# Weight rounding moved between VectorE and GpSimd, later statistics moved behind chunk 0, and the last attention group re-ordered

## The chip, the cores and the metric

The kernel runs on one core of a Trainium2 chip. The metric is the time of one launch in microseconds (us), the median over runs. Engines are written as in the profile: PE is TensorE's matmul stream (PEld its weight loads), DVE is VectorE, ACT is ScalarE, POOL is GpSimd, SP is SyncE, whose queue issues all DMAs.

## What is computed

The input `x` is (4, 1024, 128) in float32. It is normalised over its last axis; the result feeds a 16-head attention (head size 8) and a feed-forward block whose weights and activations are rounded to a 4-bit grid in blocks of 16. The output adds both to `x`:

```
xn = layernorm(x)
att = softmax((xn Wq + bq)(xn Wk + bk)^T / sqrt(8)) (xn Wv + bv)      # per head, T = 1024
a   = att Wout^T + bout
h   = silu(q4(xn) q4(w_gate)^T) * (q4(xn) q4(w_up)^T)                 # 352 wide
f   = q4(h) q4(w_down)^T
out = x + a + f
q4(v): per block of 16, scale = max|v| / 6; v / scale goes to the nearest of 0, .5, 1, 1.5, 2, 3, 4, 6; times scale
```

## The kernel before

Every engine has its own program, written out in order; semaphores tie them together. There is no planner: each engine executes its list in the order of the code.

**Front stage.** The 32 token tiles of 128 are handled in 8 chunks of 4 tiles. VectorE takes the layer-norm statistics (`statistics(i)`, 8 tiles each; `variances`, `inverse_deviations`, split into the `early` 8 tiles and the `later` 24). ScalarE takes the square root (`deviations`), writes the normalised rows (`normalised(c)`) and copies transposed rows out of PSUM (`xn_turned`, `xq_turned`). The weights of the feed-forward block lie in one tile `w_nat`: gate and up in columns 0 to 767, down in columns 768 to 1119. They are rounded once: VectorE makes the block scales and the two `tensor_scalar` steps (`binades`, `round_offset`), GpSimd the scaling, the addition, the subtraction and the scaling back, each 1120 columns wide. PE then transposes nine pieces (`turn_weights`), and ScalarE copies each (`weights_turned`). Per chunk, VectorE rounds the rows (`scales_x`, `offset_x`, `round_x`, `restore_x`), splits queries and keys into three bf16 parts (`remainders`, `third_parts`), and multiplies silu(gate) by up (`gate(c, k)`). SP writes the parts to DRAM as stacks and reads them back.

**Groups.** The 16 groups G hold 4 heads of one batch each. A group has `STEPS` = 16 steps of two halves of 8. Per step PE computes four score tiles into a ring of three PSUM banks (`scores`; entry `e`, `bank[e % 3]`), ScalarE takes the exponential of each (L871), and one step later PE multiplies the exponentials by the values (`weigh`, in two parts of 256 columns). Beside this PE computes the row scores of a half-group ahead (`row_scores`, `LEAD` = 12 steps ahead) and VectorE takes the maximum of each 1024-wide row tile (L683, `maxima`); GpSimd and SP turn the maxima into rows of the query stack (`max_parts`, `max_rows`). `ORDER` = (1, 3, 0, 2) says which of the four heads a score entry takes; an odd number reads partitions 64 and up of the stacks, an even one partitions 0 and up. Four `ffn_job`s per group, in steps 4 to 7, do the down projection. GpSimd rounds the hidden values of one chunk of rows per two groups (`scale_h`, `round_h`, `restore_h`), VectorE the rest (`rounding_share`).

**Before group 0** PE runs 12 steps of row scores alone, VectorE the maxima.

**Last group.** No row scores follow, so from step 4 on only scores, exponentials and `weigh` are left. There PE also does the output projection: `PROJ_STEPS` names seven steps, each of which projects one chunk of 4 tiles (two tiles per half-step). SP loads the attention output of batches 0 to 2 (`load_batch`), VectorE divides by the softmax sums (`normalise`) and adds the residual (`add_residual`). The softmax sums of the last group are spread by a matmul (`spread_denominators`). Chunk 7 is projected after the last step.

## Time and profile before

| | value |
|---|---|
| median of 3 runs | 809.69 us (808.08 to 809.86) |
| the profiled execution | 809.05 us, of which the profile's span is 807.3 us |
| PE busy | 744.5 us (92%) |
| DVE busy | 739.8 us (92%) |
| ACT busy | 650.6 us (81%) |
| POOL busy | 170.5 us (21%) |
| front stage, by the timeline | 0 to about 114 us |
| row scores and maxima alone | about 114 to 143 us |
| groups | about 143 to 796 us |
| end | 796 to 807.3 us |

A row of the timeline reads: start in us, duration in us, engine, line, operation, written tile <- read tiles with shapes, count, and in brackets the idle time of the engine before it with what ended it. A row with a count merges consecutive instructions of one kind; its duration is from the first start to the last end. fp32 matmuls are recorded as two instructions each (transposes as one), so `weigh` of one part counts eight.

### The profile page before, as it was taken

To read this page: it belongs to the slowest core of one execution; us is meant where nothing else is said; L and a number is where in the kernel's file an instruction comes from. 1 tells how busy PE (TensorE), PEld (TensorE's weight loads), DVE (VectorE), ACT (ScalarE), POOL (GpSimd) and SP (SyncE) were. 2 spreads that over 40 slices of the span, in tenths; PEclk is the share of its full clock that TensorE was granted. 3 is DMA by queue.
4 is the path that set the end of the run, shared out by engine and by line. 5 is a ranking of instruction groups with operands and counts; after the bars stand their busy time and mean duration, and the time that the engine had idled before them with its cause. 6 is when DMAs were issued, how large, how long until landed. Compare 5 with 4: busy or idle time off the path is not lost.

```text
span 807.3 us, 17008 instructions
## 1 busy us (share of the span) xinstructions
PE 744.5 (92%) x6815; PEld 244.2 (30%) x6815; DVE 739.8 (92%) x862; ACT 650.6 (81%) x1254; POOL 170.5 (21%) x227
## 2 busy tenths in 40 slices
PE   2688868999999999999999999999999999999996
PEld 1355531222222222222222222222222223232343
DVE  7898989999999999999999999999999999999453
ACT  2576730799999999999899989998999899989862
POOL 4200014021512151215121512151215121510100
PEclk9699985799999999999999999999999999999997
DMA  5145430202020202020202020202020202020451
GB/s 150 46 137 192 162 129 6 38 15 56 18 56 17 55 18 57 17 56 17 56 17 56 18 55 18 56 17 57 17 57 19 55 19 54 28 46 17 122 144 53
DMA packets 53039, 44.87 MB, mean 56 GB/s; under 512 B 20048, under 2 KB 41824, under 8 KB 52960
## 3 DMA queue, kind: packets, MB, share of 16 engines
q1 hardware_dynamic: 52960, 43.78, 22.1%
q8 instruction: 54, 0.88, 0.4%
q14 instruction: 25, 0.20, 0.1%
HBM read 20.14 MB, written 23.58 MB: 54 GB/s over the span
## 4 chain that ended last, share of the span: by engine, by line
DVE 57%; PE 36%; SPq 2%; issue 2%; DMA 2%; ACT 1%; ACTq 0%
DVE mx L683 47%; PE obank L1057 13%; PE mxbank L993 12%; PE bank L1022 3%; PE bank L1040 3%; DVE amax_h L608 2%; SPq L277 2%; PE mxbank L1085 1%; DMA stacks_dram<-qk_p 1%; PE bank L1037 1%; PE mxbank L959 1%; PE mxbank L961 1%; DVE stats L492 1%; DVE amax_h L617 1%; DVE late L581 1%
## 5 line engine op out<-in xcount | busy, mean ns | idle before, releaser
L871 ACT ACTIVATE probs<-bank 128x512 f32<-128x512 f32 x1024 | 552.3, 599 | 70.0 <-PE bank L1022 57.1
L683 DVE TENSOR_REDUCE mx<-mxbank 128x1 f32<-128x1024 f32 x512 | 591.0, 1211 | 16.4 <-PE mxbank L993 16.4
L993 PE MATMUL mxbank<-kst,qst 48*128 48x512 bf16 x1024 | 319.1, 393 | 21.1 <-DVE mx L683 18.2
L1057 PE MATMUL obank<-probs,v_g 128*32 128x256 f32 x4096 | 321.0, 391 | 0.0
L1022 PE MATMUL bank<-qst,kst 51*128 51x512 bf16 x1024 | 317.1, 384 | 0.7 <-ACT probs L871 0.7
L1057 PEld LDWEIGHTS obank<-probs,v_g 128*32 128x32 f32 x4096 | 84.2, 108 | 195.9 <-issue 117.3
L993 PEld LDWEIGHTS mxbank<-kst,qst 48*128 48x128 bf16 x1024 | 57.2, 94 | 235.0 <-DVE mx L683 178.0
L1022 PEld LDWEIGHTS bank<-qst,kst 51*128 51x128 bf16 x1024 | 60.2, 94 | 27.0 <-ACT probs L871 25.4
L451 POOL TENSOR_TENSOR mrow<-mxT,zero 128x32 bf16<-128x32 f32 x32 | 8.1, 252 | 245.3 <-DVE mxT L691 245.3
L221 POOL TENSOR_TENSOR late<-h_all,amax_h 128x1408 f32<-128x1408 f32 x8 | 20.7, 2588 | 143.6 <-DVE amax_h L622 143.6
L415 POOL TENSOR_TENSOR late<-late 128x1408 f32<-128x1408 f32 x8 | 25.4, 3170 | 60.0 <-DVE late L228 60.0
L443 POOL COPY v_g<-v_all 128x288 f32<-128x288 f32 x16 | 7.3, 453 | 111.4 <-PE obank L1057 111.4
L959 PE MATMUL mxbank<-wguT,late 128*128 128x352 f32 x64 | 26.4, 495 | 4.5 <-ACT late L828 3.0
L1040 PE MATMUL bank<-wdT,wguT 128*128 128x128 f32 (+1 forms) x192 | 29.9, 292 | 0.0
L834 ACT ACTIVATE probs<-mxbank 128x352 f32<-128x352 f32 x32 | 14.1, 460 | 19.4 <-PE mxbank L961 19.4
L1040 PEld LDWEIGHTS bank<-wdT,wguT 128*128 128x128 f32 (+1 forms) x192 | 23.8, 190 | 13.2 <-ACT probs L871 13.2
L417 POOL TENSOR_TENSOR late<-late 128x1408 f32<-128x1408 f32 x8 | 25.4, 3174 | 0.6
L961 PE MATMUL mxbank<-wguT,late 128*128 128x352 f32 x64 | 25.0, 472 | 0.0
L596 DVE TENSOR_TENSOR h_all<-probs,mxbank 128x352 f32<-128x352 f32 x32 | 15.9, 516 | 9.8 <-ACT probs L834 9.8
L882 ACT ACTIVATE ffn<-bank 128x128 f32<-128x128 f32 x32 | 8.9, 278 | 18.6 <-PE bank L1040 18.6
L889 ACT ACTIVATE o_e<-obank 128x512 f32<-128x512 f32 x32 | 19.3, 603 | 2.1 <-PE obank L1057 2.1
L221 POOL TENSOR_TENSOR hq<-late,amax_h 128x1408 f32<-128x1408 f32 x8 | 20.7, 2589 | 0.1
(106 smaller groups left out, 439.7 us busy)
## 6 DMA issues: line engine op xcount, KB each, us to landing
stacks_dram<-qk_p SPq DMA_DIRECT2D x96, 128.0 KB
o_dram<-o_e SPq DMA_DIRECT2D x30, 256.0 KB, 2.1
qst<-stacks_dram SPq DMA_DIRECT2D x32, 192.0 KB, 3.9
kst<-stacks_dram SPq DMA_DIRECT2D x32, 192.0 KB, 4.6
x_all<-in_x SPq DMA_DIRECT2D x4, 512.0 KB, 5.4
out_y<-h_all SPq DMA_DIRECT2D x8, 256.0 KB, 3.4
rowmax_dram<-mrow SPq DMA_DIRECT2D x96, 8.0 KB
late<-o_dram SPq DMA_DIRECT2D x3, 512.0 KB, 4.9
```

Source lines behind the costliest of these rows:

```text
L221: return engine.tensor_tensor(blocks(dst), blocks(src), scale.unsqueeze(2).to_broadcast([P, n, BLOCK]), ALU.mult)
L415: nc.gpsimd.tensor_tensor(h_a, h_a, h_b, ALU.add).then_inc(h_step, 1)
L417: nc.gpsimd.tensor_tensor(h_a, h_a, h_b, ALU.subtract).then_inc(h_step, 1)
L683: nc.vector.tensor_reduce(mx[:, half, col:col + 1], mxbank[n % 2][:, :], AX_X, ALU.max).then_inc(max_read, 1)
L871: nc.scalar.activation(probs[:, slot(G, s), ORDER[j], :], bank[e % 3][:, :], ACT.Exp, scale=SCALE).then_inc(probs_ready, 1)
L889: nc.scalar.activation(o_e[:, half, :], obank[:, :], ACT.Copy).then_inc(o_evac, 1)
L959: nc.tensor.matmul(mxbank[k % 2][:, 0:FF], xqT[:, c % 2, k * P:(k + 1) * P], wguT[:, 0, 0:FF], start=True, stop=True)
L961: nc.tensor.matmul(mxbank[k % 2][:, 512:512 + FF], xqT[:, c % 2, k * P:(k + 1) * P], wguT[:, 1, 0:FF], start=True, stop=True).then_inc(gat ...
L993: m = nc.tensor.matmul(mxbank[n % 2][:, s * 512:(s + 1) * 512], qst[64 * p:64 * p + KROWS, par, half, i, t * P:(t + 1) * P], kst[64 * p:64 ...
L1022: nc.tensor.matmul(bank[e % 3][:, :], kst[64 * p:64 * p + SROWS, par, st // CT, i, st % CT * P:(st % CT + 1) * P], qst[64 * p:64 * p + SRO ...
L1040: m = nc.tensor.matmul(dst[:, 0:P], hqT[0:rows, j * P:(j + 1) * P], wdT[0:rows, j, :], start=(j == 0), stop=(j == 2))
L1057: m = nc.tensor.matmul(obank[32 * k:32 * k + 32, cols], v_g[:, par, st, k, :], probs[:, slot(G, s), k, cols], start=(st == 0 and part == 0 ...
```

## The change

Four edits are made together.

1. **Gate and up weights.** All steps of their rounding go to VectorE, 768 columns wide, directly behind the early statistics. Only six pieces are turned in the front stage. The down weights' scaling, addition, subtraction and scaling back stay on GpSimd (352 columns wide), but now behind the last `gate`, beside the first maxima of group 0; VectorE's two steps of them (`down_offset`) stand behind the first four maxima. PE turns the three down pieces (`turn_down`) between the row scores and group 0, and ScalarE copies them (`down_turned`) in front of group 0's exponentials. Scales of the weights get a tile of their own, `amax_w`.
2. **Later statistics.** Statistics 1 to 3 and the later variances go behind `remainders(0)`; ScalarE's square root goes behind `xn_turned(1)`, in front of the first silu; the later inverse deviations behind `scales_x(1)`.
3. **Last group.** From step 5 (`LATE`) a step is done by `late_step`: two scores, `weigh` in one piece of 512 columns, two scores, then the projection in units of two tiles by the table `UNITS`. The ring has four banks there, and the heads are taken in `LATE_ORDER` = (1, 0, 3, 2). The last unit of chunk 6 stands behind the last `weigh`.
4. **Loads and stores.** `load_batch(0)` and `load_batch(1)` are issued in groups 7 and 11, `load_batch(2)` where batch 0's was; `h_a` and `h_b` move to other columns of `late`. The result tile has eight places instead of two, and `add_residual` no longer waits for a store.

```diff
-PROJ_STEPS = (7, 8, 10, 11, 12, 13, 15)
+LATE = STEPS - LEAD + 1
+LATE_ORDER = (1, 0, 3, 2)
+UNITS = {5: 1, 6: 1, 7: 1, 8: 2, 9: 2, 10: 1, 11: 1, 12: 1, 13: 1, 14: 1, 15: 1}
...
-WSTEPS, XSTEPS, HSTEPS = 4, 9, 7
+WSTEPS, XSTEPS, HSTEPS = 9, 9, 7
...
-        res = carve("h_all", 2, CT * P)
+        res = carve("h_all", CHUNKS, CT * P)
...
+        amax_w = sb("amax_w", [P, 4, WN // BLOCK], F32)
...
-        h_a = late[:, 0, 0:2, :].rearrange("p b t -> p (b t)")[:, 0:CT * FF]
-        h_b = late[:, 0, 2:4, :].rearrange("p b t -> p (b t)")[:, 0:CT * FF]
+        h_a = late[:, 0, 2:4, :].rearrange("p b t -> p (b t)")[:, 0:CT * FF]
+        h_b = late[:, 1, 2:4, :].rearrange("p b t -> p (b t)")[:, 0:CT * FF]
...
-        out_ready, out_done = sem("out_ready"), [sem(f"out_done{half}") for half in range(2)]
+        out_ready, out_done = sem("out_ready"), sem("out_done")
+        def ring(G, e):
+            at = e - entry(LATE, 0)
+            if G < GROUPS - 1 or at < 0:
+                return bank[e % 3]
+            if at % 4 == 3:
+                return mxbank[1][:, 512:1024]
+            return bank[(entry(LATE, 0) + at % 4) % 3]
+        def order(G, s):
+            return LATE_ORDER if G == GROUPS - 1 and s >= LATE else ORDER
...
-                             res[:, half, :].rearrange("p (n c) -> p n c", n=CT)).then_inc(out_done[half], 16)
+                             res[:, c, :].rearrange("p (n c) -> p n c", n=CT)).then_inc(out_done, 16)
...
-                    load_batch(0)
+                    load_batch(B - 2)
...
-                if last:
-                    for b in range(1, B - 1):
-                        load_batch(b)
-                elif not first:
+                if not first and not last:
...
+                if G % GB == GB - 1 and GB < G < GROUPS - 1:
+                    b = G // GB - 1
+                    sp.wait_ge(rden_out, (b + 1) * (GB * 16))
+                    load_batch(b)
...
-            for half in range(2):
-                sp.wait_ge(out_done[half], 16 * B)
+            sp.wait_ge(out_done, 16 * CHUNKS)
...
-            pool.wait_ge(w_scales, 1)
-            times_scale(nc.gpsimd, w_a, w_nat, amax_h[:, 3, 0:WN // BLOCK], WN // BLOCK).then_inc(w_scaled, 1)
-            pool.wait_ge(w_binades, 1)
-            nc.gpsimd.tensor_tensor(w_a, w_a, w_b, ALU.add).then_inc(w_rounded, 1)
-            pool.wait_ge(w_rounded, 1)
-            nc.gpsimd.tensor_tensor(w_a, w_a, w_b, ALU.subtract).then_inc(w_rounded, 1)
-            pool.wait_ge(w_rounded, 2)
-            times_scale(nc.gpsimd, w_nat, w_a, amax_h[:, 1, 0:WN // BLOCK], WN // BLOCK).then_inc(wq_ready, 1)
...
+            down, downs = slice(6 * P, WN), slice(6 * P // BLOCK, WN // BLOCK)
+            def scale_down():
+                pool.wait_ge(gated, CHUNKS * CT)
+                times_scale(nc.gpsimd, w_a[:, down], w_nat[:, down], amax_w[:, 3, downs], FF // BLOCK).then_inc(w_scaled, 1)
+            def round_down():
+                pool.wait_ge(w_binades, 1)
+                nc.gpsimd.tensor_tensor(w_a[:, down], w_a[:, down], w_b[:, down], ALU.add).then_inc(w_rounded, 1)
+                pool.wait_ge(w_rounded, 1)
+                nc.gpsimd.tensor_tensor(w_a[:, down], w_a[:, down], w_b[:, down], ALU.subtract).then_inc(w_rounded, 1)
+                pool.wait_ge(w_rounded, 2)
+                times_scale(nc.gpsimd, w_nat[:, down], w_a[:, down], amax_w[:, 1, downs], FF // BLOCK).then_inc(wd_ready, 1)
...
+            scale_down()
...
+            round_down()
...
+            gu, gus = slice(0, 6 * P), 6 * P // BLOCK
...
-            block_scales(dve, w_nat, WN // BLOCK, amax_h, 0, w_scales)
+            nc.vector.tensor_reduce(amax_w[:, 0, :], blocks(w_nat), AX_X, ALU.max, apply_absolute_value=True).then_inc(quant_step, 1)
...
-            dve.wait_ge(x_in[1], 48)
-            statistics(1)
-            dve.wait_ge(w_scaled, 1)
-            binades(w_a, w_b).then_inc(quant_step, 1)
+            dve.wait_ge(quant_step, 1)
+            nc.vector.tensor_scalar(amax_w[:, 1, :], amax_w[:, 0, :], 1.0 / 6.0, 1e-12, ALU.mult, ALU.max).then_inc(quant_step, 1)
+            dve.wait_ge(quant_step, 2)
+            nc.vector.reciprocal(amax_w[:, 2, :], amax_w[:, 1, :]).then_inc(quant_step, 1)
+            dve.wait_ge(quant_step, 3)
+            nc.vector.tensor_scalar(amax_w[:, 3, :], amax_w[:, 2, :], 1.0 - 2.0 ** -23, None, ALU.mult).then_inc(quant_step, 1)
+            dve.wait_ge(quant_step, 4)
+            times_scale(nc.vector, w_a[:, gu], w_nat[:, gu], amax_w[:, 3, 0:gus], gus).then_inc(quant_step, 1)
+            dve.wait_ge(quant_step, 5)
+            binades(w_a[:, gu], w_b[:, gu]).then_inc(quant_step, 1)
+            dve.wait_ge(quant_step, 6)
+            round_offset(w_b[:, gu]).then_inc(quant_step, 1)
+            dve.wait_ge(quant_step, 7)
+            nc.vector.tensor_tensor(w_a[:, gu], w_a[:, gu], w_b[:, gu], ALU.add).then_inc(quant_step, 1)
+            dve.wait_ge(quant_step, 8)
+            nc.vector.tensor_tensor(w_a[:, gu], w_a[:, gu], w_b[:, gu], ALU.subtract).then_inc(quant_step, 1)
...
-            round_offset(w_b).then_inc(w_binades, 1)
-            for i in range(2, 4):
-                statistics(i)
-            variances(later, 6, 1)
+            times_scale(nc.vector, w_nat[:, gu], w_a[:, gu], amax_w[:, 1, 0:gus], gus).then_inc(wq_ready, 1)
+            def down_offset():
+                down = slice(6 * P, WN)
+                dve.wait_ge(w_scaled, 1)
+                binades(w_a[:, down], w_b[:, down]).then_inc(wd_binades, 1)
+                dve.wait_ge(wd_binades, 1)
+                round_offset(w_b[:, down]).then_inc(w_binades, 1)
...
+                if c == 0:
+                    inverse_deviations(later, 1)
...
-                    remainders(c + 1)
+                    if c >= 0:
+                        remainders(c + 1)
...
-                    inverse_deviations(later, 1)
+                    remainders(0)
+                    dve.wait_ge(x_in[1], 48)
+                    for i in range(1, 4):
+                        statistics(i)
+                    variances(later, 6, 1)
...
+            down_offset()
...
-                wait(dve, out_done[c % 2], c // 2 * 16)
-                nc.vector.tensor_tensor(res[:, c % 2, :].rearrange("p (n c) -> p n c", n=CT),
+                nc.vector.tensor_tensor(res[:, c, :].rearrange("p (n c) -> p n c", n=CT),
...
-            for b in range(B - 1):
+            for b in range(B - 2):
...
+                    normalise(B - 2, P)
+                if c == CHUNKS - 4:
...
-                if c == CHUNKS - 4:
...
-                for i in range(9):
+                for i in range(6):
...
-                    rows = P
-                    if i < 6:
-                        rows = FT[i % 3][1]
-                        dst, kp = wguT[:, i // 3, FT[i % 3][0]:FT[i % 3][0] + rows], P
-                    else:
-                        kp = FT[i - 6][1]
-                        dst = wdT[0:kp, i - 6, :]
-                    nc.scalar.activation(dst, mxbank[i % 2][0:kp, 0:rows], ACT.Copy).then_inc(wt_copied, 1)
+                    f0, rows = FT[i % 3]
+                    nc.scalar.activation(wguT[:, i // 3, f0:f0 + rows], mxbank[i % 2][:, 0:rows], ACT.Copy).then_inc(wt_copied, 1)
+            def down_turned():
+                act.wait_ge(wt_ready, 7)
+                for i, (f0, rows) in enumerate(FT):
+                    m = nc.scalar.activation(wdT[0:rows, i, :], obank[0:rows, (i + 1) * P:(i + 2) * P], ACT.Copy)
+                m.then_inc(wt_copied, 1)
...
-            deviations(slice(8, TILES), 1)
...
+                if c == 0:
+                    deviations(slice(8, TILES), 1)
...
-                    nc.scalar.activation(probs[:, slot(G, s), ORDER[j], :], bank[e % 3][:, :], ACT.Exp,
+                    nc.scalar.activation(probs[:, slot(G, s), order(G, s)[j], :], ring(G, e)[:, :], ACT.Exp,
...
+            down_turned()
...
-                for i in range(9):
+                for i in range(6):
...
-                    if i < 6:
-                        rows = FT[i % 3][1]
-                        nc.tensor.transpose(mxbank[i % 2][:, 0:rows], w_nat[0:rows, i * P:(i + 1) * P],
-                                            ident[0:rows, 0:rows]).then_inc(wt_ready, 1)
-                    else:
-                        f0, kp = FT[i - 6]
-                        nc.tensor.transpose(mxbank[i % 2][0:kp, 0:P], w_nat[:, 6 * P + f0:6 * P + f0 + kp],
-                                            ident[:, :]).then_inc(wt_ready, 1)
-                pe.wait_ge(wt_copied, 9)
+                    rows = FT[i % 3][1]
+                    nc.tensor.transpose(mxbank[i % 2][:, 0:rows], w_nat[0:rows, i * P:(i + 1) * P],
+                                        ident[0:rows, 0:rows]).then_inc(wt_ready, 1)
+                pe.wait_ge(wt_copied, 6)
+            def turn_down():
+                pe.wait_ge(wd_ready, 1)
+                pe.wait_ge(bias_folded, 1)
+                for i, (f0, rows) in enumerate(FT):
+                    m = nc.tensor.transpose(obank[0:rows, (i + 1) * P:(i + 2) * P],
+                                            w_nat[:, 6 * P + f0:6 * P + f0 + rows], ident[:, :])
+                m.then_inc(wt_ready, 1)
...
-                wait(pe, probs_ready, G * ENTRIES + (e - (1, 1, 4)[e] if e < 3 else e - 2))
+                at = e - entry(LATE, 0)
+                if G == GROUPS - 1 and at == 3:
+                    pe.wait_ge(max_read, GROUPS * 32)
+                elif G == GROUPS - 1 and at > 3:
+                    pe.wait_ge(probs_ready, G * ENTRIES + e - 3)
+                else:
+                    wait(pe, probs_ready, G * ENTRIES + (e - (1, 1, 4)[e] if e < 3 else e - 2))
...
-                    p, i = ORDER[j] % 2, ORDER[j] // 2
-                    nc.tensor.matmul(bank[e % 3][:, :],
+                    p, i = order(G, s)[j] % 2, order(G, s)[j] // 2
+                    nc.tensor.matmul(ring(G, e)[:, :],
...
-                dst = bank[e % 3]
+                dst = ring(G, e)
...
-            def weigh(G, par, s, part):
+            def weigh(G, par, s, part, whole=False):
...
-                        pe.wait_ge(bias_folded, 1)
+                        pe.wait_ge(wt_copied, 7)
...
-                cols = slice(part * 256, (part + 1) * 256)
+                cols = slice(0, 512) if whole else slice(part * 256, (part + 1) * 256)
...
-                if part == 1:
+                if part == 1 or whole:
...
+            def project_units(s):
+                done = sum(UNITS[t] for t in UNITS if t < s)
+                for u in range(done, done + UNITS[s]):
+                    project(u // 2, (u % 2 * 2, u % 2 * 2 + 1))
+            def late_step(G, par, s):
+                if s == BT + 2:
+                    spread_denominators(0)
+                scores(G, par, s, (0, 1))
+                if s % BT == 1:
+                    scores(G, par, s, (2, 3))
+                    project_units(s)
+                    weigh(G, par, s - 1, 0, whole=True)
+                else:
+                    weigh(G, par, s - 1, 0, whole=True)
+                    scores(G, par, s, (2, 3))
+                    project_units(s)
...
-                    if last and s == BT + 2:
-                        spread_denominators(0)
...
-                    for part in range(2):
+                    if last and s >= LATE:
+                        late_step(G, par, s)
+                    for part in range(0 if last and s >= LATE else 2):
...
-                        if last and s in PROJ_STEPS:
-                            project(PROJ_STEPS.index(s), (2 * part, 2 * part + 1))
...
-                    for part in range(2):
-                        weigh(G, par, STEPS - 1, part)
+                    weigh(G, par, STEPS - 1, 0, whole=True)
+                    project(CHUNKS - 2, (2, 3))
...
+            turn_down()
...
```

## Rows read from the trace of the kernel before

**Rows 1.** The page, part 4: shares of the chain that ended last, by line.

```profile
DVE mx L683 47%; PE obank L1057 13%; PE mxbank L993 12%; PE bank L1022 3%; PE bank L1040 3%; DVE amax_h L608 2%; SPq L277 2%; PE mxbank L1085 1%; DMA stacks_dram<-qk_p 1%; PE bank L1037 1%; PE mxbank L959 1%; PE mxbank L961 1%; DVE stats L492 1%; DVE amax_h L617 1%; DVE late L581 1%
```

**Rows 2.** The timeline of the first 50 us, VectorE: start, duration, operation, idle before.

```profile
10.07 2.06 DVE L517 TENSOR_TENSOR rstd<-rstd 128x8 f32<-128x8 f32 x1
...
14.96 0.74 DVE L228 TENSOR_SCALAR probs<-probs 128x1120 f32<-128x1120 f32 x1
...
18.84 2.19 DVE L500 TENSOR_TENSOR mv<-stats 128x24 f32<-128x24 f32 x1
...
21.28 1.97 DVE L504 TENSOR_SCALAR mean<-mv 128x24 f32<-128x24 f32 x1
...
23.26 1.77 DVE L506 TENSOR_SCALAR mv<-mv 128x24 f32<-128x24 f32 x1
...
28.37 0.69 DVE L567 TENSOR_TENSOR probs<-probs 128x512 f32<-128x512 f32 x1
...
36.83 0.52 DVE L596 TENSOR_TENSOR h_all<-probs,mxbank 128x352 f32<-128x352 f32 x1 [1.42 <-ACT probs L834]
...
38.74 0.52 DVE L596 TENSOR_TENSOR h_all<-probs,mxbank 128x352 f32<-128x352 f32 x1 [1.39 <-ACT probs L834]
```

**Rows 3.** The same timeline, GpSimd.

```profile
18.42 2.56 POOL L395 TENSOR_TENSOR probs<-probs 128x1120 f32<-128x1120 f32 x1
```

**Rows 4.** The same timeline, ScalarE and TensorE.

```profile
21.81 1.64 ACT L793 ACTIVATE late<-x_all,rstd 128x128 f32<-128x128 f32 x4
...
33.58 1.54 PE L959 MATMUL mxbank<-wguT,late 128*128 128x352 f32 x2
...
34.40 1.28 ACT L834 ACT_TABLE_LOAD   x1
```

**Rows 5.** Windows of TensorE: stretch, its length, busy (count), granted clock, DMA share, GB/s.

```profile
145.00:150.00 5.00, 4.66 (x30) 0.50 0.01 2
...
150.00:155.00 5.00, 5.00 (x56) 0.97 0.00 0
```

**Rows 6.** The timeline between the front stage and the first group, by engine.

```profile
113.46 1.28 ACT L871 ACT_TABLE_LOAD   x1
...
144.02 2.13 ACT L871 ACTIVATE probs<-bank 128x512 f32<-128x512 f32 x4 [29.27 <-PE bank L1022]
...
120.52 14.10 DVE L683 TENSOR_REDUCE mx<-mxbank 128x1 f32<-128x1024 f32 x12
...
150.58 4.62 DVE L683 TENSOR_REDUCE mx<-mxbank 128x1 f32<-128x1024 f32 x4 [1.47 <-PE mxbank L993]
...
151.05 0.39 PE L993 MATMUL mxbank<-kst,qst 48*128 48x512 bf16 x1
...
151.05 0.39 PE L1022 MATMUL bank<-qst,kst 51*128 51x512 bf16 x1
...
151.59 0.64 PE L1057 MATMUL obank<-probs,v_g 128*32 128x256 f32 x8
...
28.19 0.45 PE L922 MATMUL mxbank<-ident,probs 128*96 128x128 f32 x1 [0.15 <-ACT wdT L780]
```

**Rows 7.** The timeline of the last group and the end, TensorE.

```profile
757.03 0.60 PE L1022 MATMUL bank<-qst,kst 51*128 51x512 bf16 x2
...
772.23 1.07 PE L1057 MATMUL obank<-probs,v_g 128*32 128x256 f32 x16
...
782.44 0.64 PE L1057 MATMUL obank<-probs,v_g 128*32 128x256 f32 x8
...
783.01 0.60 PE L1022 MATMUL bank<-qst,kst 51*128 51x512 bf16 x2
...
783.54 0.71 PE L1085 MATMUL mxbank<-woutT,late 128*128 128x128 f32 x4
...
784.19 0.64 PE L1057 MATMUL obank<-probs,v_g 128*32 128x256 f32 x8
...
794.27 1.50 PE L1057 MATMUL obank<-probs,v_g 128*32 128x256 f32 x24
```

9 lines of the change are left out of this document (4 added, 5 removed).

## The prediction

> **What bounds the kernel now.** I read the shares of the page first: DVE and PE are both busy 92% of the span. The chain that ended last says where each decides: maxima on VectorE 47%, `weigh` and row scores on PE 13% and 12% [rows 1]. That is the body of the groups, and the change leaves it as it is. What it touches are three places, so I read the timeline of each: the front stage, the passage into group 0, and the last group.
>
> In the front stage the chain runs through VectorE, and the reader should look for durations that don't fit the size. An operation on 8 columns takes 2.06 us and three on 24 columns take 2.19, 1.97 and 1.77 [rows 2]; four operations so small should take a fraction of that. The second ends at 21.03 with a GpSimd operation that ran from 18.42 to 20.98 [rows 3]. GpSimd's weight rounding thus stretches VectorE. Later VectorE idles 1.42 and 1.39 us ahead of the first two gates [rows 2]. In the passage VectorE is back to back (12 maxima in 14.10 us, 1.175 each), then waits 1.47 us for PE, which works at a granted clock of 0.50, the 1.2 GHz level, until 150 [rows 5, 6]. In the last group PE has no gap: start to start, `weigh` of one part takes 0.57 us (782.44 to 783.01), two scores 0.53 (to 783.54), two tiles of projection 0.65 (to 784.19) [rows 7]. A step without projection is thus 2 x 1.10 = 2.2 us of PE, and its four exponentials are 2.13 [rows 6].
>
> **Front stage.** Taken away on VectorE: the stretches, 1.9 + 2.0 + 1.8 + 1.7 = 7.4 us, as no GpSimd operation of size is left beside it (the memset of `v_g` now comes ahead of the statistics); two 1120-wide `tensor_scalar` operations, 1.4 us by the second one's 0.74 [rows 2]. Added: four two-operand operations on 768 columns and two `tensor_scalar` ones. From 0.69 us at 512 and 0.52 at 352 columns [rows 2] the slope is 1.06 ns per column, so 768 cost 0.96; the two others lie between 0.74 x 768/1120 = 0.51 and 0.74, I take 0.57. With five waits of 0.03 between them: 3.84 + 1.14 + 0.15 = 5.1 us. Statistics and inverse deviations only move. The two idles ahead of the gates, 2.8 us, vanish if VectorE arrives after the silus. Sum: 7.4 + 1.4 + 2.8 - 5.1 = 6.5; I take **-6.4 us**.
>
> Does PE keep up? Its chain (projections of chunk 0, ScalarE's rows of chunk 1 ending at 23.45 [rows 4]) can only come about 1.1 us earlier, since it also waits for the bias loads. Rows until 22.3, six turned pieces about 2.2, transposes and copy of `xq` 1.8: gates of chunk 0 start near 26.4 instead of 33.58 [rows 4]. Before, the second gate was multiplied 5.2 us after that start (38.74 against 33.58) [rows 2, 4], so it could be at 31.6; VectorE comes there at about 32.1. The slack is 0.5 us. ScalarE's square root now stands in front of the silu table's load of 1.28 us [rows 4]; by the sum above VectorE's variances end near 28.0, so the first silu can run at 29.6. Hidden. If PE stays at the 1.2 GHz level through chunk 0's second gates, 2 to 3 us come back. Bounds of this part: -7.3 to -3.5.
>
> **Passage into group 0.** VectorE gets two 352-wide `tensor_scalar` operations; by 0.74 x 352/1120 = 0.23 and 0.52 (two operands, same width) [rows 2] I take 0.36 each: +0.7 us, uncovered, as VectorE is back to back here. GpSimd's three pieces stand ahead of `restore_h(0)`, about 2.8 us; it has 5 us idle there before the maxima are turned, so nothing waits. PE turns three pieces, 0.45 each or less [rows 6], about 0.9, of which it may idle through a third: +0.6.
>
> The larger cost is on ScalarE. The exponential's table is loaded at 113.46, in the 29.27 us of idle ahead of the first exponential at 144.02 [rows 6]. The silu table, likewise, was loaded behind two copies that ran under the square root's table, directly ahead of the first silu [rows 4]. The three copies of `down_turned` need no table of their own, so by this pattern the load goes behind them, and they wait for PE at 144. Then: copies 0.8, load 1.28 [rows 6], first exponential about 146.3 + 0.7, 2.2 us late. Queued behind it are all exponentials of step 0; PE's fourth score waits for the first of them, `weigh(0)` for all four, and the row scores behind these in PE's list feed VectorE. PE regains part of it in the wait that it has anyway. By this count `weigh(0)` starts 1.8 us later. This 1.8 contains the +0.6 of PE. Passage: 0.7 + 1.8 = **+2.5 us**. Bounds: 0.7 (PE and ScalarE covered) to 4.5 (PE's warm-up from 0.50 before 150 to 0.97 behind it [rows 5] comes later still).
>
> The Trainium skill, "ScalarE: Activation LUTs" (section "Step-by-step: what each stage is for"), says of an activation whose set isn't active that "the compiler has placed an `ACT_TABLE_LOAD` right before this ACTIVATE"; the two loads in this trace stand so, and it speaks against this change. The same page (section "What ACT_TABLE_LOAD costs") adds a drain of about 1.38 us to each switch; the sum with it would be 1.4 us worse.
>
> **Groups 1 to 14.** The two loads in groups 7 and 11 are two issues each on SP, behind that group's row-maximum transfers and ahead of a store that waits for the half's end. I cost them at nothing; if they delayed the next maxima rows it would be a fraction of a microsecond, twice.
>
> **Last group.** Steps 5 to 15 ran from 757.03 to about 794.85, when `weigh(15)` began (the last of three parts in the row at 794.27 [rows 7]): 37.8 us. My unit costs give 11 x 2.2 + 12 units of 0.64 = 31.9; the rest, 5.9, is two units of batch 3, which multiply twice (about 1.09 each), three feed-forward jobs (0.87, 0.48, 0.87), the spread (1.05) and a short stall in step 9.
>
> After: (a) `weigh` in one piece is at most the 1.00 us that two parts back to back took (1.07 busy [rows 7]) instead of 1.14. (b) In `LATE_ORDER` the two scores of a pair read opposite partition halves. In the groups, a row score and a score of opposite halves start at the same 151.05, and four such matmuls take 0.54 us together (151.05 to 151.59) [rows 6], as much as two of one half in the last group. A pair then costs 0.31 to 0.33 instead of 0.53. (c) The last unit of chunk 6 moves behind `weigh(15)`. PE per step: 0.66 + 1.00 + units. But exponentials bound it from the other side: `weigh` start, +1.00, scores seen by ScalarE +0.43, two exponentials 1.09 (four take 2.13 [rows 6]), so no step is under 2.57. Steps 5 to 7: 3.17 + 2.78 + 3.17; 8 and 9: 2.94 each; 10 with the spread: 3.35; 11 to 14: 2.57 each; 15: 2.75. Sum 31.4, saved 6.4. At the end the unit of chunk 6 (1.09) is longer than the evacuation that hides it (0.8): +0.35. Net **-6.0 us**. Without (b) it would be 2.8; if the exponentials' latency were hidden, 7.1. VectorE's `normalise` and residuals keep their distance: chunk 6 needs the residual of chunk 4, done near 782.4, at about 787.
>
> **Sum.** -6.4 + 2.5 - 6.0 = -9.9 us. On the profiled execution's 809.05 that is 799.2; the median of the runs is 0.64 higher, so 799.8. I give 799.5.
>
> **Rivals.**
> - *PE binds the front stage.* The slack of 0.5 us is thin, and PE may be at half clock where it was at full. Front -3.5: 802.4. Chance 0.13.
> - *The score pairs don't overlap.* Against it: the rows at 151.05. For it: those were of two different accumulator banks and stacks. Last group -2.8: 802.7. Chance 0.14.
> - *The exponential's table is loaded early.* Against it: the silu load's place. Passage +1.3: 798.3. Chance 0.12.
> - *The switch costs more than its row,* as PE stands still longer: passage +3.9, 800.9. Chance 0.10. The skill's drain, above, would give this time.
> - *The gain is lost somewhere else:* the first two rivals at once, with a passage of 4.5, give 809.4 (between the execution and the median) - 3.5 - 2.8 + 4.5 = 807.6, within 0.2% of before or just beyond it. Chance 0.04.
> - *Slower.* PE's clock doesn't recover in group 0. At the 1.2 GHz level PE's 2.2 us of a step double at most. To lose 9.9 and the 1.6 us that count as a change, five to six more steps at that level are needed. For it: the gap now falls where PE's clock was about to rise. Against it: the exponentials follow at once and keep PE busy. Eight such steps: 817. Chance 0.03.
>
> The forecast itself gets 0.44. Range: 796.5 to 804.5. 0.2% of the time, 1.6 us, is about what a measurement of this kernel can tell from no change. Faster by more 0.93, within 0.04, slower 0.03.
>
> **What would show it.** Front: no VectorE operation of 24 columns or fewer above 0.4 us before 30 us, and `offset_x(1)`, at 39.2 before (behind the gate at 38.74 [rows 2]), near 32.8. Passage: a table load behind three copies near 145 in the old count (138 to 139 in the new), and VectorE's wait behind the 12 maxima grown from 1.47 to about 3.3 us. Last group: score pairs starting together, steps 11 to 14 at about 2.6 us, steps 5 to 15 in 31 to 32 us. The prediction is wrong if steps 11 to 14 take 2.7 or more, or if the gates wait for ScalarE again.

## The result and the profile after

The changed kernel takes 798.42 us (median of 4 runs, 798.28 to 799.03) against 809.53 (808.08 to 809.86) of the kernel before, timed beside it: a ratio of 0.9868, 95% interval 0.9851 to 0.9885. Ratios, here and below, leave out slow executions: two of the kernel before (827.72 and 825.51 us) and one of `e1_table_early` (2145.24 us). The profiled execution took 798.33 us; its span fell from 807.3 to 796.6, so 10.7 us less.

I followed four marks through both timelines: the first operation behind chunk 0's gates, the last gate, the second transposition of maxima, and the last residual. The front stage first, VectorE of the kernel after (columns as before):

```profile
10.92 0.96 DVE L238 TENSOR_TENSOR probs<-probs,amax_w 128x768 f32<-128x768 f32 x1
11.91 0.56 DVE L242 TENSOR_SCALAR probs<-probs 128x768 int32<-128x768 int32 x1
...
27.28 0.20 DVE L527 TENSOR_TENSOR mv<-stats 128x24 f32<-128x24 f32 x1
...
31.93 0.94 DVE L643 TENSOR_TENSOR h_all<-probs,mxbank 128x352 f32<-128x352 f32 x2
32.79 0.69 DVE L238 TENSOR_TENSOR probs<-late,amax 128x512 f32<-128x512 f32 x1
...
42.42 0.52 DVE L643 TENSOR_TENSOR h_all<-probs,mxbank 128x352 f32<-128x352 f32 x1 [1.17 <-ACT probs L890]
...
43.76 0.52 DVE L643 TENSOR_TENSOR h_all<-probs,mxbank 128x352 f32<-128x352 f32 x1 [0.81 <-ACT probs L890]
```

Against [rows 2]: the stretched small operations (one is shown) are back at 0.20 us, the 768-wide ones cost 0.96 and 0.56, and the first gates at 31.93 have no wait. `offset_x(1)` starts at 32.79 instead of 39.18, 6.39 us earlier. But ten microseconds later there are two new waits of 1.17 and 0.81 us. Where they come from stands in TensorE's rows and in its windows (stretch, length, busy and count, granted clock, DMA share, GB/s):

```profile
37.83 0.66 PE L1014 MATMUL bank<-ident,late 128*128 128x128 f32 x4 [2.63 <-DVE late L238]
...
39.17 1.54 PE L1022 MATMUL mxbank<-wguT,late 128*128 128x352 f32 x2
```

```profile
35.00:40.00 5.00, 2.25 (x11) 0.87 0.48 162
40.00:42.00 2.00, 2.00 (x5) 0.50 0.38 113
```

TensorE now waits 2.63 us for VectorE's rounded rows of chunk 1; behind this idle its granted clock falls to 0.50 (the 1.2 GHz level), the first pair of gate matmuls takes 1.54 where such a pair takes 0.76 at 42.47, and the gates of chunk 1 come late. The last `gate` of the front stage starts at 108.05 instead of 113.48, so 5.43 us earlier, not 6.39: 0.96 is lost in chunks 1 to 7. Where nothing is late, a chunk takes 9.98 us from `offset_x` to `offset_x`. In the changed kernel chunk 1 takes 1.43 more (32.79 to 44.20) and chunk 4 takes 0.38 more; before, only chunk 4 took more, 0.85. What stands behind chunk 4 is told with the experiments.

The passage into group 0, by engine, and its windows; compare [rows 5, 6]:

```profile
113.10 0.33 DVE L242 TENSOR_SCALAR probs<-probs 128x352 int32<-128x352 int32 x1
...
139.17 0.60 ACT L835 ACTIVATE wdT<-obank 128x128 f32<-128x128 f32 x3 [31.15 <-PE obank L985]
...
139.79 1.28 ACT L928 ACT_TABLE_LOAD   x1
...
140.13 2.36 DVE L737 TENSOR_REDUCE mx<-mxbank 128x1 f32<-128x1024 f32 x2 [0.56 <-PE mxbank L1056]
141.09 4.03 ACT L928 ACTIVATE probs<-bank 128x512 f32<-128x512 f32 x8
...
143.24 2.36 DVE L737 TENSOR_REDUCE mx<-mxbank 128x1 f32<-128x1024 f32 x2 [0.74 <-PE mxbank L1056]
...
144.23 1.93 PE L1127 MATMUL obank<-probs,v_g 128*32 128x256 f32 x16
...
147.17 1.23 DVE L737 TENSOR_REDUCE mx<-mxbank 128x1 f32<-128x1024 f32 x1 [1.58 <-PE mxbank L1056]
...
148.65 3.49 DVE L737 TENSOR_REDUCE mx<-mxbank 128x1 f32<-128x1024 f32 x3 [0.26 <-PE mxbank L1056]
```

```profile
146.00:148.00 2.00, 2.00 (x16) 0.53 0.00 0
148.00:150.00 2.00, 2.00 (x28) 1.00 0.00 0
```

The table load stands behind the three copies, and the first exponential at 141.09. VectorE waits 0.56 + 0.74 + 1.58 + 0.26 = 3.14 us instead of 1.47. The two `down_offset` operations (0.33 here, the other 0.35) displace the first transposition of maxima by 0.63 us. The second came at 155.23 before and comes at 152.18 now: of the 4.79 us of lead at the first, 1.74 are spent.

Last, TensorE in the last group and the end, against [rows 7]:

```profile
755.43 0.39 PE L1092 MATMUL bank<-qst,kst 51*128 51x512 bf16 x1
755.43 0.39 PE L1092 MATMUL mxbank<-qst,kst 51*128 51x512 bf16 x1
755.75 0.71 PE L1155 MATMUL mxbank<-woutT,late 128*128 128x128 f32 x4
...
774.46 1.06 PE L1127 MATMUL obank<-probs,v_g 128*32 128x512 f32 x8 [0.21 <-ACT probs L928]
...
777.02 1.06 PE L1127 MATMUL obank<-probs,v_g 128*32 128x512 f32 x8 [0.21 <-ACT probs L928]
...
782.14 1.07 PE L1127 MATMUL obank<-probs,v_g 128*32 128x512 f32 x8 [0.21 <-ACT probs L928]
...
792.15 0.49 PE L1159 MATMUL mxbank<-wout_last,h_all 128*128 128x128 f32 x2 [0.97 <-DVE h_all L796]
```

`weigh(15)` follows at 784.70, the spread of the sums at 786.69. The two scores of a pair start at the same 755.43, and the pair lasts 0.32 us. Between 774.46 and 777.02 lies a step of 2.56 us that ends with 0.21 us of wait for an exponential: ScalarE bounds it. Steps 5 to 15 take 754.11 to 784.70 = 30.59 us instead of 37.81. The end, from `weigh(15)` to the last residual, is 9.12 us in this execution instead of 9.64, 0.5 us shorter.

| | forecast | measured |
|---|---|---|
| chunk 0 of the front stage | -6.4 | -6.39 |
| chunks 1 to 7 | 0 | +0.96 |
| `down_offset` | +0.7 | +0.63 |
| rest of the passage | +1.8 | +1.74 |
| groups 0 (rest) to last, step 4 | 0 | +0.13 |
| steps 5 to 15 | -6.4 | -7.2 |
| end | +0.35 | -0.5 |
| sum | -9.9 | -10.7 |

### The profile page after: what moved, and what is told of

Its sections match the earlier page's. It is cut to its first block, busy times and chain, and to the rows that moved or that the text cites. A ratio compares the mean times of both kernels' runs of the same rounds, so it can differ in the third digit from the quotient of the medians.

```text
span 796.6 us, 16822 instructions
## 1 busy us (share of the span) xinstructions
PE 736.4 (92%) x6719; PEld 239.6 (30%) x6719; DVE 737.2 (93%) x868; ACT 649.4 (82%) x1254; POOL 165.5 (21%) x227
## 4 chain that ended last, share of the span: by engine, by line
DVE 58%; PE 35%; issue 2%; SPq 2%; DMA 2%; ACT 2%; ACTq 0%
DVE mx L737 47%; PE obank L1127 13%; PE mxbank L1056 12%; PE bank L1110 3%; PE bank L1092 2%; DVE amax_h L655 2%; SPq L294 2%; DMA stacks_dram<-qk_p 1%; PE bank L1107 1%; DVE late L628 1%; DVE stats L519 1%; PE mxbank L1022 1%; DVE amax_h L664 1%; DVE h_all L643 1%; PE mxbank L1155 1%
## 5 line engine op out<-in xcount | busy, mean ns | idle before, releaser
L1127 PE MATMUL obank<-probs,v_g 128*32 128x256 f32 (+1 forms) x4000 | 319.4, 397 | 1.1 <-ACT probs L928 1.0
L1092 PE MATMUL bank<-qst,kst 51*128 51x512 bf16 x1013 | 312.5, 384 | 0.8 <-ACT probs L928 0.8
L1127 PEld LDWEIGHTS obank<-probs,v_g 128*32 128x32 f32 x4000 | 82.1, 108 | 194.9 <-issue 115.8
L802 DVE TENSOR_TENSOR h_all<-mxbank,x_all 128x512 f32<-128x512 f32 x8 | 5.5, 689 | 21.1 <-PE mxbank L1155 15.6
```

What stands on the lines that cost most here:

```text
L1092: nc.tensor.matmul(ring(G, e)[:, :], kst[64 * p:64 * p + SROWS, par, st // CT, i, st % CT * P:(st % CT + 1) * P], qst[64 * p:64 * p + SROW ...
L1127: m = nc.tensor.matmul(obank[32 * k:32 * k + 32, cols], v_g[:, par, st, k, :], probs[:, slot(G, s), k, cols], start=(st == 0 and part == 0 ...
```

## The experiments

All edits are made on the changed kernel. Ratios are to the kernel before, timed on the same chip; they are compared, since the medians of before moved between 809.5 and 810.7. Each has an interval of 1.1 to 1.9 us on either side, so a difference of two ratios below some 2 us proves nothing by itself; there the rows of the traces have to tell. `e2` stands for `e2_same_half`, and so on.

**The last group: its order, the pairs, `weigh`.** First the steps as they were, with three banks, `PROJ_STEPS` and two parts.

```diff
-LATE = STEPS - LEAD + 1
+LATE = STEPS + 1
+PROJ_STEPS = (7, 8, 10, 11, 12, 13, 15)
...
-                    weigh(G, par, STEPS - 1, 0, whole=True)
-                    project(CHUNKS - 2, (2, 3))
+                    for part in range(2):
+                        weigh(G, par, STEPS - 1, part)
```

> The changed kernel with steps 5 to 15 of the last group and its end as in the kernel before; front stage, passage and loads stay changed. Theory (edits are additive): it loses the 7.2 us of the steps and 0.5 of the end, near 806.1, so front and passage alone are worth 3 us. Rival: with all loads already there, the old order of the last group would be nearly as fast as the new one; under 3 us lost.

806.13 us, 0.9958 (0.9942 to 0.9973). Against 0.9868 that is 7.3 us: all that edit 3 brings. In its trace steps 5 to 15 take 37.81 us again and the end 9.64, both as before. Then the head order alone:

```diff
-LATE_ORDER = (1, 0, 3, 2)
+LATE_ORDER = ORDER
```

> The changed kernel with LATE_ORDER = ORDER, so both scores of a pair read the same partition half. Theory: a pair costs PE 0.53 instead of 0.32 us; the seven steps that PE bounds (5 to 10, 15) lose 0.42 each and steps 11 to 14 go from 2.56 to 2.72: 3.6 us slower than the changed kernel, near 802.0. Rival: pairs of matmuls to different banks overlap whatever half they read; no difference.

802.19 us, 0.9901 (0.9877 to 0.9924). TensorE of this kernel:

```profile
776.66 0.60 PE L1092 MATMUL bank<-qst,kst 51*128 51x512 bf16 x2
...
777.19 0.71 PE L1155 MATMUL mxbank<-woutT,late 128*128 128x128 f32 x4
777.83 0.39 PE L1092 MATMUL mxbank<-qst,kst 51*128 51x512 bf16 x1
778.06 0.38 PE L1092 MATMUL bank<-qst,kst 51*128 51x512 bf16 x1
```

The pair takes 0.53 again, its second score starts 0.23 behind the first, the step takes 2.71 and has no wait for ScalarE: TensorE is the bound. Steps 5 to 15 take 33.30 us instead of 30.59, so the pairing is worth 2.71 us there; by the ratios it is 2.7, and by the medians against the kernel below, timed beside it, 3.5. The expectation of 3.6 was too high. And `weigh` in two parts, back to back:

```diff
-                    weigh(G, par, s - 1, 0, whole=True)
+                    weigh(G, par, s - 1, 0)
+                    weigh(G, par, s - 1, 1)
```

> The changed kernel with weigh in two parts of 256 columns back to back in the late steps. Theory: the one piece saves only the gap between parts; two parts back to back took 1.00 us before, the same as one piece now (1.00 start to start), so nothing changes: within 0.3 us. Rival, by the prediction's 1.14 against 1.00: 11 steps of 0.14, 1.5 us slower, near 799.9.

798.72 us, 0.9855 (0.9838 to 0.9872). No loss: two parts directly behind one another take 1.00 us like the whole, and steps 5 to 15 take 30.65 us against 30.59. The prediction's term (a) is the adjacency, not the width.

**The loads.** `load_batch(0)` and `load_batch(1)` go back to the last group, the rest stays.

```diff
-                    load_batch(B - 2)
+                    load_batch(0)
...
+                if last:
+                    for b in range(1, B - 1):
+                        load_batch(b)
...
-                if G % GB == GB - 1 and GB < G < GROUPS - 1:
+                if False:
```

> The changed kernel with the loads of batches 0 to 2 in the last group, in the order of before. Theory: batch 1 is there about 7 us after its issue at 758, near 765, and its first projection stands in step 8 near 764; PE waits 1 to 2 us, near 799.9. Rival, as the prediction costed the moved loads: nothing in either direction, 798.4.

802.67 us, 0.991 (0.9894 to 0.9926): 3.4 us slower than the changed kernel by the ratios, 4.3 by the medians. Its VectorE and TensorE rows:

```profile
765.75 1.29 DVE L789 TENSOR_TENSOR late<-late 128x512 f32<-128x512 f32 x2 [11.32 <-DMA late<-rden_dram]
...
767.79 0.68 PE L1158 MATMUL mxbank<-woutT,late 128*128 128x128 f32 x4 [2.75 <-DVE h_all L805]
...
769.91 1.29 DVE L789 TENSOR_TENSOR late<-late 128x512 f32<-128x512 f32 x2 [1.67 <-DMA late<-rden_dram]
...
770.49 1.94 PE L1130 MATMUL obank<-probs,v_g 128*32 128x512 f32 x8
```

Batch 1 can be divided only at 765.75, VectorE stands in `normalise` for 11.32 us with the residuals queued behind it, and TensorE waits 2.75 us for a residual to free its bank. In the changed kernel the divisions of batches 0 and 1 are done by 756.15. Behind this wait TensorE's granted clock is 0.50 from 770 to 772 us, and the `weigh` at 770.49 takes 1.94 us where it takes 1.06; the expectation of 1 to 2 us had only the wait. Steps 5 to 15 take 35.16 us, 4.57 more than in the changed kernel. Edit 4 is thus not free of effect: without it edit 3 gives back 4.57 of the 7.22 us that it saves in these steps.

**The front stage: what stretches VectorE, and the late statistics.** The memset of `v_g` is put behind four GpSimd additions on 1024 columns that run beside VectorE's weight rounding.

```diff
+            pool.wait_ge(ident_ok, 1)
+            pool.wait_ge(quant_step, 1)
...
+            for i in range(4):
+                nc.gpsimd.tensor_tensor(vj, ij, ij, ALU.add).then_inc(junk_ok, 1)
+                pool.wait_ge(junk_ok, i + 1)
             nc.gpsimd.memset(v_g[:, :, :, :, :], 0.0).then_inc(vg_zero, 1)
```

> The changed kernel with four additional GpSimd additions of 1024 columns (result overwritten, unread) that start when VectorE has the weights' block maxima, so GpSimd works beside VectorE as in the kernel before, about 9 us. Theory: VectorE's two-operand and tensor_scalar operations in that stretch are stretched by GpSimd's; VectorE has about 7 us of them there, and the front stage ends 4 to 8 us later, 802 to 806. Rival: only small operations suffer and the large ones pass; under 2 us.

804.83 us, 0.9943 (0.9929 to 0.9957). The cause and three of the stretched operations:

```profile
9.07 7.84 POOL L413 TENSOR_TENSOR v_g<-ident 128x1024 f32<-128x1024 f32 x4 [5.26 <-DVE amax_w L569]
9.26 1.75 DVE L553 SCALAR_TENSOR_TENSOR rstd<-rstd,varE 128x8 f32<-128x8 f32 x1
...
15.03 2.69 DVE L239 TENSOR_TENSOR probs<-probs,amax_w 128x768 f32<-128x768 f32 x1
...
17.75 1.43 DVE L243 TENSOR_SCALAR probs<-probs 128x768 int32<-128x768 int32 x1
```

One on 8 columns takes 1.75 us instead of 0.17 and one on 768 columns 2.69 instead of 0.96, as if it stood still for most of one GpSimd operation (7.84 / 4 = 1.96 each). The third, 1.43 instead of 0.56, runs beside the memset that followed, at 16.96, and its end beside the copy behind that. Five operations are stretched, by 6.8 us together, and `offset_x(1)` starts at 39.49 instead of 32.79, 6.70 us later; the last gate is 6.58 later. The Trainium skill, "SBUF — State Buffer", section "Who interferes with whom", has VectorE with two SBUF inputs and a GpSimd operation that reads SBUF contend for a port; the 2.69 agrees.

Now the later statistics ahead of chunk 0 again, the other half of the idle removed:

```diff
+            dve.wait_ge(x_in[1], 48)
+            for i in range(1, 4):
+                statistics(i)
+            variances(later, 6, 1)
...
-                    dve.wait_ge(x_in[1], 48)
-                    for i in range(1, 4):
-                        statistics(i)
-                    variances(later, 6, 1)
```

> The changed kernel with the later statistics and variances (about 5.6 us of VectorE) ahead of chunk 0's rounding instead of behind remainders(0). VectorE's amount of work is the same. Theory: rows and with them the gates of chunk 0 come 4 to 5.6 us later, so VectorE idles ahead of the first gates again, 2 us or more, near 800.4. Rival: VectorE's total sets the front stage and the place doesn't matter; within 0.3 us.

800.56 us, 0.9884 (0.9866 to 0.9902), by the ratios 1.3 us slower than the changed kernel (median against median 2.1), which is within the intervals. VectorE:

```profile
32.73 0.52 DVE L648 TENSOR_TENSOR h_all<-probs,mxbank 128x352 f32<-128x352 f32 x1 [0.58 <-ACT probs L891]
34.43 0.52 DVE L648 TENSOR_TENSOR h_all<-probs,mxbank 128x352 f32<-128x352 f32 x1 [1.18 <-ACT probs L891]
34.87 0.68 DVE L238 TENSOR_TENSOR probs<-late,amax 128x512 f32<-128x512 f32 x1
```

The two waits, 1.76 us together, are back and `offset_x(1)` starts at 34.87 instead of 32.79. At this mark edit 2 is worth about 2 us of the 6.39, edit 1 the rest.

**The new waits in chunk 1.** Four matmuls without use fill TensorE's idle behind the gates of chunk 0.

```diff
+                if c == 0:
+                    for _ in range(4):
+                        nc.tensor.matmul(bank[0][:, 0:3 * P], ident[:, :], wqkvT[:, :, :].rearrange("p a b -> p (a b)"),
+                                         start=True, stop=True)
```

> The changed kernel with four additional fp32 matmuls of 384 columns on PE behind the last gates of chunk 0, where PE idles 2.63 us; nobody reads their result. Theory: PE's clock falls in that idle time and the gates of chunk 1 run at the lower level; with PE kept busy VectorE's waits of 1.17 and 0.81 us ahead of two gates of chunk 1 become 0 and 0.66 as in the kernel before, and the kernel gains about 1 us (797.4). Rival: the waits come from the order of work and stay, with 0 or a small loss.

798.51 us, 0.9863 (0.9843 to 0.9884): no gain that can be told. A window and VectorE of this kernel, and behind them the same window in `e3_last_group_as_before`, whose front stage is that of the changed kernel, without the four matmuls:

```profile
40.00:42.00 2.00, 2.00 (x7) 1.00 0.42 121
```

```profile
41.98 0.52 DVE L643 TENSOR_TENSOR h_all<-probs,mxbank 128x352 f32<-128x352 f32 x1 [0.71 <-ACT probs L890]
```

```profile
40.00:42.00 2.00, 2.00 (x8) 1.00 0.38 111
```

The clock stays at 1.00, and the waits are 0.71 and 0.66 instead of 1.17 and 0.81. But it isn't shown that the four matmuls kept it there. Nine traces have the changed kernel's front stage without them. In four (`e2`, `e3`, `e9`, `e13`) the clock stayed at 1.00 up to 42 us as well, and chunk 1 has one wait of 0.66, as before; in five (the changed kernel, `e5`, `e6`, `e11`, `e12`) it fell to 0.50. So the low clock does make the waits in chunk 1. Yet on the whole the last gate is not earlier without it: it stands at 107.26 to 109.54 in the four, at 107.57 to 108.10 in the five, and at 107.86 here. What takes the time back is a wait in chunk 4, of ScalarE for the stores of query and key parts to DRAM. It is there before the change, in the changed kernel and in `e3`:

```profile
70.79 0.69 ACT L808 ACTIVATE qk_p<-bank,bqk_sb 128x512 bf16<-128x512 f32 x1 [2.14 <-DMA stacks_dram<-qk_p]
```

```profile
65.35 0.69 ACT L864 ACTIVATE qk_p<-bank,bqk_sb 128x512 bf16<-128x512 f32 x1 [1.66 <-DMA stacks_dram<-qk_p]
```

```profile
64.85 0.69 ACT L865 ACTIVATE qk_p<-bank,bqk_sb 128x512 bf16<-128x512 f32 x1 [2.56 <-DMA stacks_dram<-qk_p]
```

The last gate follows this copy by 42.69, 42.70 and 42.70 us (113.48, 108.05, 107.55). Eleven traces have the wait, and in nine of them this distance lies between 42.68 and 42.70, whichever clock chunk 1 had. So the stores held the front stage already before the change, and the copy behind them comes 5.44 us earlier now, not 6.39. In `e3` chunk 1 loses nothing and chunk 4 takes 1.27 more than 9.98 us, where the changed kernel loses 1.43 and 0.38. This is read from the traces; no run here moves the stores.

**The passage.** An extra one-column exponential ahead of `down_turned` draws the table load into ScalarE's idle:

```diff
+                nc.scalar.activation(junk[:, :], bqk[:, 0:1], ACT.Exp)
                 act.wait_ge(wt_ready, 7)
```

> The changed kernel with one extra exponential of one column ahead of the wait in down_turned, so that the exponential's table is loaded in ScalarE's idle time. Theory: the load behind the three copies is on the path; the first exponential of group 0 starts 1.3 us earlier (near 139.8 instead of 141.1) and the whole kernel ends 1.0 to 1.3 us earlier, near 797.2. Rival: the copies and PE's three turned pieces set the passage and the load is only beside it; then under 0.3 us.

Three timed runs gave 796.97 to 799.67, the ratio is 0.9857 (0.9833 to 0.988): no difference that can be told. The profiled execution is the one of 2145.24 us, so no row of it is used. Then the same with `turn_down` between row-score steps 9 and 10:

```diff
-            turn_down()
+                if k == 9:
+                    turn_down()
```

> As e1_table_early, and PE turns the down weights after ten of the twelve steps of row scores instead of behind them. Theory: ScalarE's copies and table load are then all in idle time and the whole 1.74 us of the passage behind the maxima come back; PE's 0.9 us fall among row scores where it idles only 0.19 us per 2.35, so VectorE loses 0.3 to 0.7 us there. Net 1.0 to 1.5 us faster than the changed kernel, near 797.1. Rival: the passage is set by PE's half clock, which stays; then at most 0.5 us.

797.66 us, 0.9846 (0.9828 to 0.9865); the interval overlaps that of the changed kernel. ScalarE, VectorE, TensorE, then a window:

```profile
107.56 1.28 ACT L834 ACT_TABLE_LOAD   x1
...
139.32 2.13 ACT L930 ACTIVATE probs<-bank 128x512 f32<-128x512 f32 x4 [4.73 <-PE bank L1094]
...
143.09 1.93 PE L1129 MATMUL obank<-probs,v_g 128*32 128x256 f32 x16
...
146.03 1.23 DVE L738 TENSOR_REDUCE mx<-mxbank 128x1 f32<-128x1024 f32 x1 [1.60 <-PE mxbank L1058]
...
147.96 3.49 DVE L738 TENSOR_REDUCE mx<-mxbank 128x1 f32<-128x1024 f32 x3 [0.70 <-PE mxbank L1058]
```

```profile
147.00:148.00 1.00, 1.00 (x9) 0.63 0.00 0
```

Table and copies are out of the way, and the first exponential starts at 139.32 instead of 141.09. Yet from transposition to transposition of maxima the passage takes 22.09 us, 22.31 in the changed kernel and 20.57 before. TensorE stays at 0.50 until about 147.7, as in the changed kernel (147.9), and VectorE waits for it 1.60 and 0.70 us. Eight traces have the changed kernel's passage as it is, and it takes 21.92 to 22.54 us in them, so even the 0.2 us gained here are within their scatter. These eight also point to what sets it: the later the clock rises behind the start of the first `weigh`, the longer the passage, without exception, from 2.7 us and 21.92 (`e4`) over 3.7 and 22.31 (the changed kernel) to 4.2 and 22.54 (`e6`). So a second bound, TensorE at the 1.2 GHz level, lies right behind the table load.

So can the clock be kept or raised? One attempt adds a score-like matmul to each of the 48 row scores:

```diff
+                    nc.tensor.matmul(bank[(2, 0)[fp]][:, :], qst[64 * fp:64 * fp + KROWS, 0, 0, 0, 0:P],
+                                     kst[64 * fp:64 * fp + KROWS, 0, 0, 0, :], start=True, stop=True)
```

> The changed kernel with one additional bf16 matmul of 512 columns behind each of PE's 48 row-score matmuls ahead of group 0, result unread. Theory: PE then stays at 2.4 GHz through this stage and group 0's first steps run at full clock: 2 to 3 us faster than the changed kernel, near 796. Rival: the clock falls all the same in PE's wait of 2.7 us near 114 us; then four matmuls per row tile take about 1.7 us against VectorE's 1.175 and the kernel is up to 12 us slower.

802.52 us, 0.9909 (0.989 to 0.9928): slower. The other adds one fp32 matmul of 128 rows to each of the last 12 row scores:

```diff
+                    if k >= 9:
+                        for _ in range(1):
+                            nc.tensor.matmul(bank[part % 2][:, 0:P], ident[:, :], wqkvT[:, 0, :], start=True, stop=True)
```

> The changed kernel with one additional fp32 matmul of 128 columns with all 128 rows (result unread) behind each of the last 12 row-score matmuls ahead of group 0. Theory: the passage is set by PE's low clock, which rose only 2 to 4.5 us after the first weigh in all kernels so far; these matmuls raise it before group 0, for which VectorE loses 1 to 1.5 us first, and group 0's steps 0 to 2 win 2 to 3 us: 796.5 to 798. Rival: the clock stays low until weigh; then 3 us slower, near 801.5.

806.25 us, 0.9961 (0.9946 to 0.9975). The same with the early table and `turn_down` at step 10:

> As e12_full_rows, with the table loaded early and the down weights turned after ten steps of row scores. Theory: with the clock up, ScalarE's copies and load are what is left of the passage, and taking them away is worth another 1 to 1.5 us: 795.5 to 797. Rival: as in the run with the low clock, that is worth 0.3 us or less.

805.29 us, 0.9949 (0.9936 to 0.9962). Windows of the first of the three, then of the second:

```profile
110.00:112.00 2.00, 1.81 (x8) 0.94 0.16 54
112.00:114.00 2.00, 2.00 (x6) 0.50 0.00 0
```

```profile
150.00:154.00 4.00, 4.00 (x25) 0.50 0.00 0
...
155.00:156.00 1.00, 1.00 (x12) 0.65 0.00 0
```

In the first the clock falls near 112, behind 2 us in which TensorE was busy for 1.81 us, and stays at 0.50 in 2 us in which it is busy for 2.00. In the second it stays at 0.50 through 4 us without a gap, and rises within 155 to 156. At that level the extra matmuls only make VectorE wait (0.42 per two maxima in the first; 1.29 per maximum in the second). In thirteen traces, all but that of `e1`, the clock rises 2.0 to 4.7 us after the first `weigh` of group 0 starts, wherever that is (144.23 to about 147.9 in the changed kernel, 143.09 to 147.7 with `turn_down` early, 147.34 to 149.3 with the score-like matmuls, 152.33 to 155.7 and 151.62 to 154.3 with the fp32 matmuls). Whether it is `weigh` that raises it, and why these fillers didn't, stays open.

## Why the prediction was right, and where not

**Chunk 0: right in VectorE's sum.** -6.4 forecast, -6.39 measured, with 0.96 and 0.56 for the new operations and no wait at the gates. Its premise, that GpSimd stretches VectorE, was shown by making the stretch again. TensorE's gates of chunk 0 start at 24.95, not near the 26.4 of the prediction; the slack on TensorE's side was wider than feared.

**Chunks 1 to 7: missed.** The step that failed is a term put at nothing without a look: the prediction carries chunk 0's gain to the last gate and asks only whether TensorE keeps up, and that for chunk 0 only. What it overlooked are the stores. ScalarE waited 2.14 us for them at 70.79 in the kernel before, which [rows 4] don't reach, and the last gate moves with this wait: 5.44 us earlier at the copy, 5.43 at the gate, so 0.96 of the 6.39 is lost. TensorE does run out of work for 2.63 us and comes back at the 1.2 GHz level, which makes the waits in chunk 1; but where the clock stayed up, the last gate stood no earlier. The rival in which TensorE binds the front stage thus came true as a visible wait, one chunk later than it was looked for, and not as the price of 2.9 us.

**Passage: sizes right, the path only in part.** 0.63 for 0.7 and 1.74 for 1.8, the table load where [rows 4] had it. But `weigh(0)` starts 14.36 us behind the first transposition instead of 13.13, so 1.23 later and not 1.8; the other 0.5 is lost behind it, where the clock rises 3.7 us after the start of `weigh(0)` instead of 2.5. That both add up to 1.74 is in part luck: the eight traces of this passage lie 1.35 to 1.97 above the 20.57 of before. The rival with the table early put the passage at 1.3 instead of 2.5; tried, together with `turn_down` early, it is 2.15 instead of 2.37 (0.63 and 22.09 or 22.31 less 20.57). Behind the copies, which end at 139.77, the load starts at 139.79, and the first exponential follows the load by 0.02 us: no drain is seen, so the rival of a dearer switch falls. The Trainium skill, "ScalarE: Activation LUTs", section "What ACT_TABLE_LOAD costs", adds a drain of about 1.38 us to each switch; this trace disagrees, with 0.02 us on either side of the load.

**Groups: +0.13, as good as nothing.** But costing edit 4 at nothing was half an answer. I priced what the loads do where they go to, not what they would do if they had stayed, now that projections start two steps earlier: 4.57 us in the steps, 3.4 to 4.3 in the times.

**Last group: right mechanism, wrong sizes.** (b) is shown; the rival without it had a price of 3.2 us, and 2.71 is measured in the steps. Steps 11 to 14 take 2.56, forecast 2.57, by exactly the path through ScalarE. (a), `weigh` in one piece, is worth nothing in itself. Steps 5 to 9 were 0.2 to 0.3 too long each in the forecast. The term that was mis-sized is the unit of projection: I took 0.64 each; two units in a row take 1.09, and one that a feed-forward job follows 0.54 (755.75 to 756.29), while in front of scores or `weigh` it takes 0.65. In steps 5 to 7 the feed-forward work behind the unit was mis-sized as well, 0.77 instead of 0.87 and 0.42 instead of 0.48, and in step 9 the four scores in a row, 0.53 instead of 0.66. Step 15 was 0.4 too short: the forecast had 1.09 for its unit that multiplies twice, but left out the exponentials. The `weigh` at 782.14 waits for one, and `weigh(15)` starts at 784.70, right behind the last exponential, which ends at 784.64. Net -7.2 instead of -6.4; the 30.59 us lie just under the 31 to 32 that the prediction gave as its sign.

**End: the sign is that of one execution.** The 0.35 for the unit of chunk 6 is there as 0.25 (`weigh(15)` to spread 1.99 us against 1.74). In the profiled execution TensorE's clock stays at 1.00 to the end; before, it was 0.50 in 800 to 805, and a pair of last projections took 0.80 where it now takes 0.49 (792.15). That is worth more than the unit costs, but the edit doesn't bring it reliably. Eleven traces have this end, and it takes 9.11 to 9.84 us in them. In `e2`, `e5`, `e9` and `e11` the clock fell, the pair takes 0.79 or 0.80 again and the end 9.82 to 9.84, 0.2 more than the 9.64 before. So the forecast of a small loss was right where the clock falls, and the 0.5 us gained here are luck.

The two unforeseen losses and the two unforeseen gains, +1.1 and -1.65, cancel in part, which is why the sum is closer than its parts. That is luck too, the more so as the last gate (107.26 to 109.54 with the same front stage) and the end (9.11 to 9.84) differ from execution to execution.

## What to carry to other kernels

When an operation is far too long for its size, look which other engine runs beside it; here that was most of the front stage's gain. When a stall is priced, look for the next bound behind it: taking the table load and the copies out of the way brings nothing here that stands out of the scatter, since the clock holds the same place, and a gain at chunk 0 ends at the stores in chunk 4. Before a loss of a microsecond in one trace is put down to a cause, read the same stretch in other traces of the same code. And price a moved load twice, where it goes and where it was, against the new times of its consumers.

## What the runs showed of the hardware

- Two bf16 score matmuls that read opposite partition halves and write different banks start together: a pair lasts 0.32 us, with both on one half 0.53.
- An 8-column VectorE operation beside a GpSimd addition takes 1.75 us instead of 0.17, and a 768-column `tensor_scalar` beside a GpSimd memset 1.43 instead of 0.56.
- The granted clock stood at 0.50 through 4 us in which TensorE was busy for 4.00 us (`e12`, 150 to 154), and fell to 0.50 behind 2 us in which it was busy for 1.81 (`e9`, 110 to 112); it rose 2.0 to 4.7 us after the start of the first `weigh` in thirteen traces.
- The clock of the same code differs from execution to execution: in chunk 1 it fell to 0.50 in five traces and stayed at 1.00 in four.
